# Gate weights of a transformer layer: loaded in fp32 by SyncE and cast by ScalarE instead of loaded with a cast by GpSimd, with part of x1 kept in HBM meanwhile

## The chip, the cores and the metric

The kernel runs on the 8 cores of one Trainium2 chip. Each core computes 2048 of the 16384 tokens (half of one of four sequences) with all the weights, and no core talks to another. The metric is the device time of the slowest core in microseconds (us).

## The reference

One layer: x (4, 4096, 2048) in fp32, attention with a window of 256 keys and 4 sink keys, then a feed-forward block with ternary weights.

```python
x = x + attn(layernorm(x), wq, wk, wv, wo)     # 16 heads, 4 kv heads, head dim 128
h = layernorm(x)                               # of the new x
g = (h @ gate_w.T) * gate_s                    # gate_w (5632, 2048)
u = (h @ up_w.T) * up_s                        # up_w   (5632, 2048)
x = x + ((silu(g) * u) @ down_w.T) * down_s    # down_w (2048, 5632)
```

## The kernel before

A core goes through these stages one after the other. (1) Layer norm, transposes, keys and values. (2) Queries. (3) Attention for 16 query tiles. (4) The output projection (line 671), whose sum with x is kept as `x1_sb` in SBUF: 16 token tiles of 128x2048 in bf16, 4 KB of each partition for a tile. (5) The feed-forward block, for two halves ("spans", `sp`) of 1024 tokens, which is what the change touches.

In each span, `ln2_apply` (lines 626 to 655) scales the eight x1 tiles on ScalarE into one fp32 buffer `xnst2`, TensorE transposes them, and VectorE copies the result to `xn2T`. The gate/up stage (lines 687 to 738) then goes over 44 chunks `i` of 128 intermediate channels. For each it does four groups of 16 matmuls of 512 columns: gate (line 707) and up (713) for the first 512 tokens, then both for the other 512. ScalarE makes silu of the gate sums into `silub` (718), and VectorE multiplies this with the up sums into `h_a`, from chunk 36 on `h_b` (732). The bf16 weights stand in four buffers `gub`: 0 and 1 for gate, 2 and 3 for up, in turn. GpSimd's queue loads both with a cast from fp32 (694, 698), each when the matmuls of two chunks before have left its buffer.

The down stage goes over 44 chunks `ci` of down weights, as 4 blocks `dmg` of 512 output columns with 11 chunks `i4` each. A chunk comes as fp32 by a SyncE DMA into one of two buffers `dnf` (`dn_dma`, 746), ScalarE casts it into one of two `dnb` (`dn_cast`, 755), and 4 x 8 matmuls (777 and 784) use it, with all eight PSUM banks summing over a whole block. At the end of a block VectorE multiplies with the scale `dsb_sb` (796) and adds x1 (802), and SyncE stores 256 KB per tile from one of two buffers `osb` (805). During the first span's down stage `ln2_stats` also makes the statistics of the second span on VectorE and ScalarE.

There is no scheduler: each engine and each DMA queue runs its instructions in the order of the calls of `em`. An instruction waits for semaphores that `emit` derives from what it reads, writes and shares memory with (`alias`). Two rules of `Prog.op` matter. A wait for a DMA semaphore is always for all DMAs that were issued on it so far, and a DMA itself waits until all earlier ones on its semaphore have landed:

```python
            if s in DMA_SEMS:
                v = self.cnt[s]
...
            if inc_sem in DMA_SEMS and self.cnt[inc_sem] > 0:
                if w.get(inc_sem, 0) < self.cnt[inc_sem]:
                    w[inc_sem] = self.cnt[inc_sem]
```

SyncE carries the x loads, `dsb_sb` (739), the down weights and the stores, in this order. While an instruction waits there, all behind it wait too. `dsb_sb` and all the down weights share the semaphore `ds`. The x loads of the output projection (660) use `x2a` and `x2b`, the stores `sa` and `sb`.

Of the kernel before, what the change touches and what calls it, by code (L numbers as in the profile page):

```python
# [15 lines left out]
D = 2048  # L16
# [136 lines left out]
def build_nc(debug=False):  # L153
# [19 lines left out]
    dide = nc.dram_tensor("ide", [128, 128], F32, kind="ExternalInput").ap()  # L173
    dcst = nc.dram_tensor("cst", [128, 4], F32, kind="ExternalInput").ap()
    dout = nc.dram_tensor("out", [TOK, D], F32, kind="ExternalOutput").ap()

    SB_BASE = 16512

    def sb(name, off, shape, dtype):
        import math as _m  # L180
        nb = off + SB_BASE + int(np.prod(shape[1:])) * (
            4 if dtype == F32 else 2)
        assert nb <= 229376, (name, nb)
        return nc.alloc_sbuf_tensor_at(name, shape, dtype,
                                       offset=off + SB_BASE).ap()
# [49 lines left out]
           for i in range(2)]  # L235
    dnf = [sb(f"dnf_{i}", off, [128, D], F32)
           for i, off in enumerate((165376, 177664))]
    osb = [sb(f"osb_{i}", 198144 + 4096 * i, [128, 512], F32)
           for i in range(2)]
    xnst2 = sb("xnst2", 206336, [128, 1024], F32)  # L240
# [33 lines left out]
    r_gub = [Res() for _ in range(4)]  # L274
    r_dnb = [Res(), Res()]
    r_dnf = [Res(), Res()]
    r_osb = [Res(), Res()]
    r_stats = [Res(), Res()]
    r_bst = [Res() for _ in range(4)]
# [378 lines left out]
    for t in range(NT):  # L658
        for half in range(2):
            em("sync", lambda e, t=t, half=half: e.dma_start(  # L660
                out=xbuf2[half],
                in_=dxo[128 * t:128 * t + 128,
                        1024 * half:1024 * half + 1024]),
               writes=[r_xb2[half]],
               alias=(([r_xnT[tt] for tt in range(NBT)] +
                       [r_mk[0], r_mk[1]] + list(r_ex)) if t == 0 else ()),
               sem=("x2a", "x2b")[half])
        for dmg in range(4):
            ob = dmg if t % 2 == 0 else 4 + dmg
            em("tensor", lambda e, t=t, dmg=dmg, ob=ob: [  # L670
                e.matmul(ph(ob), lhsT=aoall[:, hh, 128 * t:128 * t + 128],  # L671
                         rhs=wot_sb[dmg][:, hh, :],
                         start=(hh == 0), stop=(hh == NH - 1))
                for hh in range(NH)][-1],
               reads=[r_ao[t], r_wot[dmg]], writes=[r_pb[ob]])
            em("vector", lambda e, t=t, dmg=dmg, ob=ob: e.tensor_add(
                x1_sb[:, t, 512 * dmg:512 * dmg + 512], ph(ob),
                xbuf2[dmg // 2][:, 512 * (dmg % 2):512 * (dmg % 2) + 512]),
               reads=[r_pb[ob], r_xb2[dmg // 2]], writes=[r_x1[t]],
               alias=([r_kfm, r_vtm, r_qall]  # L680
                      if (t == 0 and dmg == 0) else ()))
        if t < 8:
            ln2_stats(0, t)

    for sp in range(NSPAN):
        for tt in range(8):
            ln2_apply(sp, tt)
        for i in range(IC):
            gsl = i % 2
            usl = 2 + (i % 2)  # L690
            al_g = ([r_wot[0], r_wot[3], r_pt[0], r_pt[1]] +
                    list(r_ex) + list(r_pr)
                    if (sp == 0 and i < 2) else ())
            em("gpsimd", lambda e, i=i, gsl=gsl: e.dma_start(
                out=gub[gsl], in_=dgt[i], max_dma_last_dim=8192),
               writes=[r_gub[gsl]],
               alias=list(al_g) + [r_dnb[gsl]], sem=("ga", "gb")[gsl])
            em("gpsimd", lambda e, i=i, usl=usl: e.dma_start(
                out=gub[usl], in_=dut[i], max_dma_last_dim=8192),
               writes=[r_gub[usl]],  # L700
# [52 lines left out]
        def dn_cast(ci):  # L753
# [3 lines left out]
               reads=[r_dnf[dsl]], writes=[r_dnb[dsl]],  # L757
               alias=([r_gub[dsl]] if ci < 2 else ()))

        dn_dma(0)  # L760
        dn_cast(0)
        dn_dma(1)
        for ci in range(NCH):
# [3 lines left out]
                dn_dma(ci + 2)  # L767
            if ci + 1 < NCH:
                dn_cast(ci + 1)
            if sp == 0 and 4 <= ci < 36 and ci % 4 == 0:  # L770
                ln2_stats(1, (ci - 4) // 4)
            for k in range(4):
# [19 lines left out]
            for tt in range(8):  # L792
                t = 8 * sp + tt
                oslot = tt % 2
                em("vector", lambda e, t=t, tt=tt, dmg=dmg, oslot=oslot:
                   e.tensor_mul(osb[oslot], ph(tt),  # L796
                                dsb_sb[:, 512 * dmg:512 * dmg + 512]),
                   reads=[r_pb[tt], r_dsb], writes=[r_osb[oslot]],
                   alias=([r_gub[2 + oslot]]
                          if (sp == 0 and dmg == 0 and tt < 2) else ()))  # L800
                em("vector", lambda e, t=t, oslot=oslot, dmg=dmg:
                   e.tensor_add(osb[oslot], osb[oslot],
                                x1_sb[:, t, 512 * dmg:512 * dmg + 512]),
                   reads=[r_x1[t]], writes=[r_osb[oslot]])
                em("sync", lambda e, t=t, dmg=dmg, oslot=oslot: e.dma_start(
                    out=dout[128 * t:128 * t + 128,
                             512 * dmg:512 * dmg + 512],
                    in_=osb[oslot]),
                   reads=[r_osb[oslot]], sem=("sa", "sb")[oslot])
# [89 lines left out]
```

How the kernel before makes its waits and increments, by code:

```python
        def run(eng):  # L822
            for fn, waits, inc_sem, inc_n in queue:
                for s, v in waits:
                    eng.wait_ge(sem_handles[s], v)
                if fn is None:
                    continue
                inst = fn(eng)
                if isinstance(inst, list):
                    assert len(inst) == inc_n, (len(inst), inc_n)
                    for i_ in inst:
                        i_.then_inc(sem_handles[inc_sem], 1)
                elif inc_sem is not None:
                    inst.then_inc(sem_handles[inc_sem], inc_n)
```

## Time and profile before

| | us |
|---|---|
| timed runs | 3500.83 and 3778.27, median 3639.55 |
| profiled execution | 3491.5 |
| span of the slowest core in it | 3490.0 |
| spans of its eight cores | 3473.2 to 3490.0 |
| TensorE busy | 2944.2 |
| VectorE busy | 930.4 |
| ScalarE busy | 823.0 |
| GpSimd busy | 106.3 |

All durations below come from the profiled execution. Its time is 1.5 us more than its longest span. The two timed runs are 277 us apart, and the median lies in the middle between them. The cores work independently of each other, and their spans differ by 17 us. PE is TensorE, PEld its weight loads, DVE VectorE, ACT ScalarE, POOL GpSimd and SP SyncE; "SPq" is a DMA that SyncE issues.

### The profile page before, as it was taken

Reading aid. Unit: us, or ns where it says so; the run is one execution under the profiler, and the core shown is the slowest. Engines: PE = TensorE matmul, PEld = TensorE weight load, DVE = VectorE, ACT = ScalarE, POOL = GpSimd, SP = SyncE. Lnnn points to the kernel's source line nnn. Section 1 sums busy time; section 2 is a strip of 40 time slices with the busy share of each in tenths; the row PEclk is TensorE's granted clock in tenths of the full one; section 3 lists DMA queues with packets and bytes.
Section 4 is the critical chain, followed back from the end, with each engine's and each line's share of the span. In section 5 each row is a group of like instructions: output and inputs, shape, how many; then the busy total and the mean of one; then the engine's idle time right before and its main releaser. Section 6 shows DMA issues by size and latency. Waiting matters only on the chain.

```text
span 3490.0 us, 43517 instructions; the slowest of 8 cores (3473.2 to 3490.0 us)
## 1 busy us (share of the span) xinstructions
PE 2944.2 (84%) x13214; PEld 1380.3 (40%) x13472; DVE 930.4 (27%) x1998; ACT 823.0 (24%) x1700; POOL 106.3 (3%) x202
## 2 busy tenths in 40 slices
PE   4999977776669969999998877776999999888776
PEld 2554444444424444444443322224444444322222
DVE  4531268888823121111111011103111111000111
ACT  2420056666622021010111322212101101121111
POOL 0000000000000000000000000000000000000000
PEclk9999977778889969999999998996999999999899
DMA  6212220000052224444443343322444444334332
GB/s 158 97 31 43 37 34 6 8 8 6 6 111 77 79 36 73 79 79 73 78 80 86 120 135 119 121 95 43 80 73 76 81 74 74 96 118 136 121 116 89
DMA packets 63296, 266.19 MB, mean 76 GB/s; under 512 B 7140, under 2 KB 9316, under 8 KB 49252
## 3 DMA queue, kind: packets, MB, share of 16 engines
q0 software_dynamic: 30816, 113.26, 19.7%
q1 hardware_dynamic: 32264, 150.14, 12.9%
q8 instruction: 125, 2.05, 0.2%
q14 instruction: 91, 0.75, 0.1%
HBM read 359.84 MB, written 16.78 MB: 108 GB/s over the span
## 4 chain that ended last, share of the span: by engine, by line
PE 78%; issue 8%; DVE 6%; DMA 5%; ACT 2%; DVEq 0%; ACTq 0%; SPq 0%; POOLq 0%
PE pb L784 18%; PE pb L707 17%; PE pb L713 17%; PE pb L435 6%; PE pb L671 6%; PE pb L508 5%; DVE pb L477 2%; DMA out<-osb 2%; PE pb L394 2%; PE pb L642 2%; PE pb L463 1%; PE pb L376 1%; DMA wot<-wot 1%; PE pb L512 1%; ACT xnst L633 1%
## 5 line engine op out<-in xcount | busy, mean ns | idle before, releaser
L707 PE MATMUL pb<-xn2T,gub 128*128 128x512 bf16 x2760 | 635.0, 380 | 3.3 <-DVE xn2T L650 0.4
L713 PE MATMUL pb<-xn2T,gub 128*128 128x512 bf16 x2758 | 632.1, 379 | 3.1
L784 PE MATMUL pb<-dnb,h_a 128*128 128x512 bf16 x2192 | 539.5, 387 | 82.0 <-PE pb L784 70.5
L707 PEld LDWEIGHTS pb<-xn2T,gub 128*128 128x128 bf16 x2816 | 276.4, 98 | 334.3 <-issue 4.1
L713 PEld LDWEIGHTS pb<-xn2T,gub 128*128 128x128 bf16 x2816 | 275.6, 98 | 332.2
L718 ACT ACTIVATE silub<-pb,gs_sb 128x512 f32<-128x512 f32 x176 | 121.0, 687 | 1079.6 <-PE pb L707 1079.6
L784 PEld LDWEIGHTS pb<-dnb,h_a 128*128 128x128 bf16 x2240 | 202.0, 98 | 420.4 <-issue 228.7
L732 DVE SCALAR_TENSOR_TENSOR h_a<-pb,us_sb,silub 128x512 bf16<-128x512 f32 x144 | 108.2, 751 | 889.6 <-PE pb L713 889.6
L755 ACT CAST dnb<-dnf 128x2048 bf16<-128x2048 f32 x88 | 167.0, 1898 | 661.8 <-PE pb L784 549.8
L508 PE MATMUL pb<-idf,pr 128*128 128x128 f32 x768 | 192.1, 378 | 106.7 <-DVE stats L494 102.4
L671 PE MATMUL pb<-wot,aoall 128*128 128x512 bf16 x1004 | 227.8, 388 | 24.4 <-DMA wot<-wot 23.2
L435 PE MATMUL pb<-xnT,wqb 128*128 128x512 bf16 x1003 | 219.9, 379 | 1.1
L796 DVE TENSOR_TENSOR osb<-pb,dsb_sb 128x512 f32<-128x512 f32 x64 | 44.1, 690 | 565.0 <-PE pb L784 521.3
L508 PEld LDWEIGHTS pb<-idf,pr 128*128 128x128 f32 x768 | 117.1, 194 | 159.5 <-issue 158.4
L671 PEld LDWEIGHTS pb<-wot,aoall 128*128 128x128 bf16 x1024 | 101.7, 100 | 150.4 <-issue 34.8
L517 ACT CAST pt<-pb 128x384 bf16<-128x384 f32 x256 | 122.7, 479 | 142.4 <-PE pb L512 137.5
L486 ACT ACTIVATE ex<-pb,stats 128x388 bf16<-128x388 f32 x256 | 146.2, 571 | 28.2 <-DVE stats L494 18.4
L480 DVE TENSOR_REDUCE stats<-pb 128x1 f32<-128x388 f32 x256 | 144.0, 562 | 27.1 <-DVE pb L477 0.9
L435 PEld LDWEIGHTS pb<-xnT,wqb 128*128 128x128 bf16 x1024 | 100.2, 98 | 120.6
L477 DVE TENSOR_TENSOR pb<-pb,mk 128x388 f32<-128x388 f32 x256 | 143.6, 561 | 2.5 <-DMA mk<-mask 2.3
L784 PE MATMUL pb<-dnb,h_b 128*128 128x512 bf16 x504 | 120.0, 378 | 17.1 <-PE pb L784 16.2
L777 PE MATMUL pb<-dnb,h_a 128*128 128x512 bf16 x64 | 32.7, 556 | 103.9 <-DVE osb L796 78.5
(75 smaller groups left out, 1881.9 us busy)
## 6 DMA issues: line engine op xcount, KB each, us to landing
dnf<-dnt SPq DMA_DIRECT2D x88, 1024.0 KB, 4.9
gub<-gt POOLq DMA_DIRECT2D x88, 512.0 KB, 5.1
gub<-ut POOLq DMA_DIRECT2D x88, 512.0 KB, 5.5
xb<-xo SPq DMA_DIRECT2D x16, 1024.0 KB, 4.9
xb<-xo SPq DMA_DIRECT2D x32, 512.0 KB, 3.8
out<-osb SPq DMA_DIRECT2D x64, 256.0 KB, 2.5
wqb<-wqt POOLq DMA_DIRECT2D x16, 512.0 KB, 6.2
wot<-wot POOLq DMA_DIRECT2D x4, 2048.0 KB, 27.5
```

The lines of the kernel that those rows point to most:

```text
L435: e.matmul(ph(qb), lhsT=wqb[sl][:, dc, :], rhs=xnT[:, dc, HALO + 512 * g:HALO + 512 * g + 512], start=(dc == 0), stop=(dc == DC - 1))
L477: em("vector", lambda e, qi=qi, sbk=sbk: e.tensor_add(ph(sbk)[:, 0:SC_N], ph(sbk)[:, 0:SC_N], mkb[qi % 2]), reads=[r_mk[qi % 2]], writes=[ ...
L480: em("vector", lambda e, sbk=sbk, j=j: e.reduce_max(st_neg[j], ph(sbk)[:, 0:SC_N], AX.X, negate=True), reads=[r_pb[sbk]], writes=[r_bst[j] ...
L486: em("scalar", lambda e, sbk=sbk, j=j: e.activation(exb[j][:, 0:SC_N], ph(sbk)[:, 0:SC_N], AF.Exp, bias=st_neg[j], accum_out=st_sum[j]), r ...
L508: e.transpose(out=ph(tb)[:, 128 * s:128 * s + 128], in_=prb[pslot][:, 128 * s:128 * s + 128], identity=idf)
L517: e.copy(ptb[psl][:, 0:3, j, :], ph(tb)[:, 0:384].rearrange("p (s q) -> p s q", s=3)),
L671: e.matmul(ph(ob), lhsT=aoall[:, hh, 128 * t:128 * t + 128], rhs=wot_sb[dmg][:, hh, :], start=(hh == 0), stop=(hh == NH - 1))
L707: e.matmul(ph(gb), lhsT=gub[gsl][:, dc, :], rhs=xn2T[:, dc, 512 * grp:512 * grp + 512], start=(dc == 0), stop=(dc == DC - 1))
L713: e.matmul(ph(ub), lhsT=gub[usl][:, dc, :], rhs=xn2T[:, dc, 512 * grp:512 * grp + 512], start=(dc == 0), stop=(dc == DC - 1))
L718: em("scalar", lambda e, i=i, gb=gb: e.activation(silub, ph(gb), AF.Silu, scale=gs_sb[:, i:i + 1]), reads=[r_pb[gb], r_misc], writes=[r_silu],
L755: em("scalar", lambda e, dsl=dsl: e.copy(dnb[dsl].rearrange("p k h -> p (k h)"), dnf[dsl]), reads=[r_dnf[dsl]], writes=[r_dnb[dsl]], alias ...
L784: e.matmul(ph(tt), lhsT=h_ap(i, tt), rhs=dnb[dsl][:, k, :], start=(i == 0), stop=(i == IC - 1))
```

## The change

The gate weights no longer come by GpSimd. `g_dma` loads a chunk in fp32 (1 MB) from SyncE into one of two buffers `gf`, and `g_cast` casts it on ScalarE into the same `gub` as before. The load of chunk i+2 and the cast of chunk i+1 are issued ahead of the work on chunk i. The up weights stay as they were.

SBUF has no room for `gf`, so it lies where the first four x1 tiles of the span are. These tiles (0 to 3 and 8 to 11) are stored to a new HBM tensor `x1spill` on SyncE during the output projection. In the down stage each block's 512 columns of them come back into `x1r`, in the same place, by `x1_reload`: four DMAs of 128x512 bf16 (128 KB) on SyncE, all four on one semaphore (`x2a` for blocks 0 and 2, `x2b` for 1 and 3). Block 0 is reloaded ahead of the first down weights, each later one at chunk i4 = 5 of the block before. The output add reads `x1r` for these tiles.

```diff
--- before.py
+++ after.py
@@ -173,6 +173,7 @@
     dide = nc.dram_tensor("ide", [128, 128], F32, kind="ExternalInput").ap()
     dcst = nc.dram_tensor("cst", [128, 4], F32, kind="ExternalInput").ap()
     dout = nc.dram_tensor("out", [TOK, D], F32, kind="ExternalOutput").ap()
+    dx1 = nc.dram_tensor("x1spill", [TOK, D], BF16, kind="Internal").ap()
 
     SB_BASE = 16512
 
@@ -235,6 +236,11 @@
            for i in range(2)]
     dnf = [sb(f"dnf_{i}", off, [128, D], F32)
            for i, off in enumerate((165376, 177664))]
+    gf = [[sb(f"gf_{s}{j}", 75264 + 32768 * s + 8192 * j, [128, D], F32)
+           for j in range(2)] for s in range(2)]
+    x1r = [[sb(f"x1r_{s}{j}", 75264 + 32768 * s + 4096 * j,
+               [128, 4, 512], BF16) for j in range(2)]
+           for s in range(2)]
     osb = [sb(f"osb_{i}", 198144 + 4096 * i, [128, 512], F32)
            for i in range(2)]
     xnst2 = sb("xnst2", 206336, [128, 1024], F32)
@@ -274,6 +280,9 @@
     r_gub = [Res() for _ in range(4)]
     r_dnb = [Res(), Res()]
     r_dnf = [Res(), Res()]
+    r_gf = [Res(), Res()]
+    r_x1r = [Res(), Res()]
+    r_x1sp = [Res() for _ in range(NT)]
     r_osb = [Res(), Res()]
     r_stats = [Res(), Res()]
     r_bst = [Res() for _ in range(4)]
@@ -679,22 +688,49 @@
                reads=[r_pb[ob], r_xb2[dmg // 2]], writes=[r_x1[t]],
                alias=([r_kfm, r_vtm, r_qall]
                       if (t == 0 and dmg == 0) else ()))
+        if t % 8 < 4:
+            em("sync", lambda e, t=t: e.dma_start(
+                out=dx1[128 * t:128 * t + 128, :], in_=x1_sb[:, t, :]),
+               reads=[r_x1[t]], writes=[r_x1sp[t]], sem="sa")
         if t < 8:
             ln2_stats(0, t)
 
     for sp in range(NSPAN):
         for tt in range(8):
             ln2_apply(sp, tt)
+        def g_dma(i):
+            gsl = i % 2
+            em("sync", lambda e, i=i, gsl=gsl, sp=sp: e.dma_start(
+                out=gf[sp][gsl],
+                in_=dgt[i].rearrange("p c h -> p (c h)")),
+               writes=[r_gf[gsl]],
+               alias=([r_x1[8 * sp + 2 * gsl], r_x1[8 * sp + 2 * gsl + 1]]
+                      if i < 2 else ()),
+               sem=("ga", "gb")[gsl])
+
+        def g_cast(i):
+            gsl = i % 2
+            al = ([r_wot[0], r_wot[3], r_pt[0], r_pt[1]] +
+                  list(r_ex) + list(r_pr) + [r_dnb[gsl]]
+                  if (sp == 0 and i < 2) else
+                  ([r_dnb[gsl]] if i < 2 else []))
+            em("scalar", lambda e, gsl=gsl, sp=sp: e.copy(
+                gub[gsl].rearrange("p c h -> p (c h)"), gf[sp][gsl]),
+               reads=[r_gf[gsl]], writes=[r_gub[gsl]], alias=al)
+
+        g_dma(0)
+        g_cast(0)
+        g_dma(1)
         for i in range(IC):
             gsl = i % 2
             usl = 2 + (i % 2)
+            if i + 2 < IC:
+                g_dma(i + 2)
+            if i + 1 < IC:
+                g_cast(i + 1)
             al_g = ([r_wot[0], r_wot[3], r_pt[0], r_pt[1]] +
                     list(r_ex) + list(r_pr)
                     if (sp == 0 and i < 2) else ())
-            em("gpsimd", lambda e, i=i, gsl=gsl: e.dma_start(
-                out=gub[gsl], in_=dgt[i], max_dma_last_dim=8192),
-               writes=[r_gub[gsl]],
-               alias=list(al_g) + [r_dnb[gsl]], sem=("ga", "gb")[gsl])
             em("gpsimd", lambda e, i=i, usl=usl: e.dma_start(
                 out=gub[usl], in_=dut[i], max_dma_last_dim=8192),
                writes=[r_gub[usl]],
@@ -757,6 +793,18 @@
                reads=[r_dnf[dsl]], writes=[r_dnb[dsl]],
                alias=([r_gub[dsl]] if ci < 2 else ()))
 
+        def x1_reload(d):
+            xsl = d % 2
+            for tt in range(4):
+                em("sync", lambda e, d=d, xsl=xsl, tt=tt, sp=sp: e.dma_start(
+                    out=x1r[sp][xsl][:, tt, :],
+                    in_=dx1[128 * (8 * sp + tt):128 * (8 * sp + tt) + 128,
+                            512 * d:512 * d + 512]),
+                   reads=[r_x1sp[8 * sp + tt]], writes=[r_x1r[xsl]],
+                   alias=([r_gf[0], r_gf[1]] if tt == 0 else ()),
+                   sem=("x2a", "x2b")[xsl])
+
+        x1_reload(0)
         dn_dma(0)
         dn_cast(0)
         dn_dma(1)
@@ -767,6 +815,8 @@
                 dn_dma(ci + 2)
             if ci + 1 < NCH:
                 dn_cast(ci + 1)
+            if i4 == 5 and dmg + 1 < 4:
+                x1_reload(dmg + 1)
             if sp == 0 and 4 <= ci < 36 and ci % 4 == 0:
                 ln2_stats(1, (ci - 4) // 4)
             for k in range(4):
@@ -798,10 +848,15 @@
                    reads=[r_pb[tt], r_dsb], writes=[r_osb[oslot]],
                    alias=([r_gub[2 + oslot]]
                           if (sp == 0 and dmg == 0 and tt < 2) else ()))
-                em("vector", lambda e, t=t, oslot=oslot, dmg=dmg:
-                   e.tensor_add(osb[oslot], osb[oslot],
-                                x1_sb[:, t, 512 * dmg:512 * dmg + 512]),
-                   reads=[r_x1[t]], writes=[r_osb[oslot]])
+                if tt < 4:
+                    xsrc = x1r[sp][dmg % 2][:, tt, :]
+                    xread = r_x1r[dmg % 2]
+                else:
+                    xsrc = x1_sb[:, t, 512 * dmg:512 * dmg + 512]
+                    xread = r_x1[t]
+                em("vector", lambda e, oslot=oslot, xsrc=xsrc:
+                   e.tensor_add(osb[oslot], osb[oslot], xsrc),
+                   reads=[xread], writes=[r_osb[oslot]])
                 em("sync", lambda e, t=t, dmg=dmg, oslot=oslot: e.dma_start(
                     out=dout[128 * t:128 * t + 128,
                              512 * dmg:512 * dmg + 512],
```

Where the instructions go, in the order in which each queue takes them. SyncE at the start of the first span's down stage, before: the load of `dsb_sb` and behind it the down weights.

```order
L739 DMA dsb_sb<-dsb 128x2048 [waits t,v]
L746 DMA dnf_91<-dnt 128x2048 [waits ds,t,v]
L746 DMA dnf_92<-dnt 128x2048 [waits ds]
L746 DMA dnf_91<-dnt 128x2048 [waits ds,s]
L746 DMA dnf_92<-dnt 128x2048 [waits ds,s]
```

The same place now, up to the second reload, which is inside block 0.

```order
L775 DMA dsb_sb<-dsb 128x2048 [waits t,v]
L799 DMA x1r_97<-x1spill 128x512 [waits ga,gb,s,sa,x2a]
L799 DMA x1r_97<-x1spill 128x512 [waits sa,x2a] x3
L782 DMA dnf_91<-dnt 128x2048 [waits ds,t,v]
L782 DMA dnf_92<-dnt 128x2048 [waits ds]
...
L782 DMA dnf_92<-dnt 128x2048 [waits ds,s]
L799 DMA x1r_98<-x1spill 128x512 [waits ga,gb,s,sa,x2b]
L799 DMA x1r_98<-x1spill 128x512 [waits sa,x2b] x3
L782 DMA dnf_91<-dnt 128x2048 [waits ds,s]
```

Four reloads stand between `dsb_sb` and the first `dnf`, and four between two `dnf` of the block; each waits for `x2a` or `x2b`, the semaphore of the reload before it.

ScalarE at the start of the first span's gate/up stage, before: the sixteen scalings of `ln2_apply`, then the 88 silus, then the casts of down weights.

```order
L633 ACTIVATE xnst_95<-x_55,stats 128x1024 [waits s,t,v] x15
L718 ACTIVATE silub<-pb,gs_sb 128x512 [waits c,s,t,wo3]
L718 ACTIVATE silub<-pb,gs_sb 128x512 [waits c,s,t,v] x87
L755 CAST dnb_89<-dnf_91 128x2048 [waits ds,ga,t]
```

The same place now.

```order
L642 ACTIVATE xnst_103<-x_55,stats 128x1024 [waits s,t,v] x15
L717 CAST gub_85<-gf_93 128x2048 [waits ga,s,t,v,wo0,wo3]
L717 CAST gub_86<-gf_94 128x2048 [waits gb,s,t,v,wo0,wo3]
L754 ACTIVATE silub<-pb,gs_sb 128x512 [waits c,s,t,wo3]
L754 ACTIVATE silub<-pb,gs_sb 128x512 [waits c,s,t,v]
L717 CAST gub_85<-gf_93 128x2048 [waits ga,s,t]
L754 ACTIVATE silub<-pb,gs_sb 128x512 [waits c,s,t,v] x2
```

Two casts stand ahead of the first silu, and then one ahead of each pair; a cast waits for its load (`ga` or `gb`) and for TensorE (`t`) to have left the buffer.

## Rows read from the trace of the kernel before

**Rows 1.** The chain that ended last: share of the span by engine.

```profile
PE 78%; issue 8%; DVE 6%; DMA 5%; ACT 2%; DVEq 0%; ACTq 0%; SPq 0%; POOLq 0%
```

**Rows 2.** Busy time by stage, core 6; the window's length is the first number after it.

```profile
core 6: us, PE busy (x) PEld busy (x) DVE busy (x) ACT busy (x) POOL busy (x), PEclk, DMA share, GB/s
...
1286.00:1895.00 609.00, 605.83 (x2759) 275.77 (x2814) 66.31 (x89) 61.76 (x89) 44.39 (x84) 1.00 0.44 73
1895.00:2358.00 463.00, 350.72 (x1396) 129.40 (x1421) 62.09 (x79) 118.23 (x135) 0.53 (x1) 0.92 0.36 121
...
2413.00:3022.00 609.00, 605.83 (x2760) 275.71 (x2815) 66.13 (x89) 61.75 (x89) 44.38 (x84) 1.00 0.44 73
3022.00:3490.00 468.00, 345.71 (x1382) 127.01 (x1408) 44.13 (x65) 83.50 (x44) 0.00 (x0) 0.91 0.35 119
```

**Rows 3.** Costliest groups: busy us, mean ns of one, idle before it and its releaser.

```profile
L718 ACT ACTIVATE silub<-pb,gs_sb 128x512 f32<-128x512 f32 x176 | 121.0, 687 | 1079.6 <-PE pb L707 1079.6
...
L755 ACT CAST dnb<-dnf 128x2048 bf16<-128x2048 f32 x88 | 167.0, 1898 | 661.8 <-PE pb L784 549.8
```

**Rows 4.** Timeline at the first gate/up stage's start: start, duration, instruction, idle before.

```profile
1282.68 1.24 ACT L633 ACTIVATE xnst<-x,stats 128x1024 f32<-128x1024 bf16 x1 [2.45 <-PE pb L642]
...
1284.31 1.94 PE L642 MATMUL pb<-idf,xnst 128*128 128x128 f32 x8 [1.78 <-ACT xnst L633]
...
1286.46 4.88 PE L707 MATMUL pb<-xn2T,gub 128*128 128x512 bf16 x15 [0.22 <-DVE xn2T L650]
```

**Rows 5.** Timeline at the first down stage's start.

```profile
1895.81 0.33 SPq L739 DMA_DIRECT2D dsb_sb<-dsb  x1
...
1901.43 80.35 SPq L746 DMA_DIRECT2D dnf<-dnt  x12
1906.37 1.90 ACT L755 CAST dnb<-dnf 128x2048 bf16<-128x2048 f32 x1 [13.31 <-DMA dnf<-dnt]
...
1908.63 3.57 PE L777 MATMUL pb<-dnb,h_a 128*128 128x512 bf16 x8 [12.95 <-ACT dnb L755]
```

**Rows 6.** DMA issues: KB each, median us from issue to landing.

```profile
dnf<-dnt SPq DMA_DIRECT2D x88, 1024.0 KB, 4.9
...
xb<-xo SPq DMA_DIRECT2D x32, 512.0 KB, 3.8
out<-osb SPq DMA_DIRECT2D x64, 256.0 KB, 2.5
...
mk<-mask SPq DMA_DIRECT2D x16, 194.0 KB, 2.4
```

**Rows 7.** Timeline in block 1 of the first down stage, around ci = 16.

```profile
2059.53 24.20 SPq L746 DMA_DIRECT2D dnf<-dnt  x4
...
2064.53 1.90 ACT L755 CAST dnb<-dnf 128x2048 bf16<-128x2048 f32 x1 [5.08 <-DMA dnf<-dnt]
...
2073.80 1.90 ACT L755 CAST dnb<-dnf 128x2048 bf16<-128x2048 f32 x1 [2.42 <-PE pb L784]
...
2081.59 1.89 PE L784 MATMUL pb<-dnb,h_a 128*128 128x512 bf16 x8 [0.26 <-PE pb L784]
```

**Rows 8.** Timeline in block 0 of the first down stage, around ci = 5.

```profile
1945.21 1.90 ACT L755 CAST dnb<-dnf 128x2048 bf16<-128x2048 f32 x1 [5.76 <-PE pb L784]
...
1953.78 1.90 ACT L755 CAST dnb<-dnf 128x2048 bf16<-128x2048 f32 x1 [0.44 <-PE pb L784]
...
1971.07 1.89 PE L784 MATMUL pb<-dnb,h_a 128*128 128x512 bf16 x8 [0.26 <-PE pb L784]
```

**Rows 9.** The output stores, line 805: time from issue to landing.

```profile
DMA to landing us min/median/max: 2.4/2.5/5.6
```

**Rows 10.** Timeline of the output projection, VectorE from tile 8 to tile 9.

```profile
1132.20 0.69 DVE L676 TENSOR_TENSOR x<-pb,xb 128x512 bf16<-128x512 f32 x1 [2.76 <-PE pb L671]
1135.58 0.69 DVE L676 TENSOR_TENSOR x<-pb,xb 128x512 bf16<-128x512 f32 x1 [2.69 <-PE pb L671]
1139.11 0.69 DVE L676 TENSOR_TENSOR x<-pb,xb 128x512 bf16<-128x512 f32 x1 [2.83 <-PE pb L671]
```

## The prediction

> **What bounds the kernel now.** I read the chain of waits first. TensorE holds 78% of it, "issue" 8%, and the DMAs 5% [rows 1], so a change pays where it takes idle time from TensorE, and costs where it adds some. Next I cut the span into stages [rows 2]. The gate/up stage, which is the one the change rewrites, takes 609.0 us in each half of the tokens. TensorE is busy for 605.83 of them at a granted clock of 1.00 (its upper level, 2.4 GHz). The stage has 44 x 64 = 2816 matmuls, so one goes by every 609.0 / 2816 = 0.216 us, and only 609.0 - 605.83 = 3.2 us of the stage are idle. The gate weights come from a GpSimd DMA there, and TensorE does not wait for them. So there is nothing to win inside this stage beyond 2 x 3.2 = 6.4 us, whichever queue brings the weights.
>
> The down stage is different: 463 and 468 us, of which TensorE is busy 351 and 346. At its entry there is a chain with TensorE idle: the load of `dsb` is issued at 1895.81, the first load of down weights only at 1901.43 (it waits for `dsb`, which has the same semaphore), its cast runs at 1906.37, and the first matmul at 1908.63 [rows 5]. TensorE has been out of work since 1895.7, so whatever goes between the first two issues on SyncE's queue is paid in full. That is where I look for the price of the change.
>
> **The change part by part.**
>
> *Gate loads from SyncE, cast by ScalarE (removes 88 GpSimd DMAs, adds 88 SyncE DMAs and 88 casts).* A ScalarE cast of the same shape takes 1.90 us, 88 would be 167 us [rows 3]. In one round of 609.0 / 44 = 13.84 us ScalarE then has 2 x 0.69 (silu) + 1.90 = 3.3 us of work. The cast of chunk i+1 stands ahead of both silus of chunk i; it waits for the gate matmuls of chunk i-1, which are finished 3.45 us (16 x 0.216) before that chunk ends, so it is over about 1 us before chunk i begins, and the first silu of chunk i is due 3.45 us after that. The fp32 tile of chunk i+2 is asked for when the cast of chunk i is over, two rounds (27.7 us) before its own cast; a load of 1 MB lands in 4.9 us [rows 6]. Price 0, hidden by the matmuls. If that cover were gone, TensorE would wait 1.90 us x 88 = 167 us, but the margins are ten microseconds and more.
>
> *First cast of each half.* `g_cast(0)` stands behind the sixteen ScalarE scalings of `ln2_apply`. The last of these ends at 1282.68 + 1.24 = 1283.92, so the cast runs to about 1285.9; the last transposes end at 1286.25 and the first gate matmul starts at 1286.46 [rows 4]. It fits with half a microsecond to spare. Bounds: 0 and 1.9 us per half; I take 0, which is the row's own margin. The load for it is free to start when the first two tiles have been scaled, some 40 us earlier, and GpSimd's `ut` loads only come earlier than before.
>
> *Spill of x1 (8 stores of 512 KB on SyncE's queue).* The store of tile t waits for VectorE's fourth add of that tile, and the two x loads of tile t+1 are now behind it. In the stretch where VectorE has least else to do, the fourth add of a tile is at 1132.20, the first add of the next at 1135.58 and the second at 1139.11 [rows 10]. A load issued at 1132.20 + 0.69 + two issues of 0.33 = 1133.6 lands 3.8 us later [rows 6], at 1137.4; the first add slips by 1.8 us, ends at 1138.1 and the second is on time. TensorE alternates between two sets of four banks and does not see it. Price 0. The first four tiles have VectorE busy with statistics anyway, and have more room.
>
> *The reload ahead of the down stage.* Four loads of 128 KB share the semaphore x2a, and each waits for the one before, so three landings pass before the first load of down weights is issued. No row has a 128 KB load of 1 KB lines. The nearest are the mask (194 KB, 2.4 us) and the output stores (256 KB, 2.5 us) [rows 6]; I take 2.4. If the first reload runs beside the `dsb` load, the fourth is issued at 1896.1 + 0.3 + 3 x 2.5 = 1903.9 and the down weights at 1904.3, which is 2.9 us later than 1901.43. If it lands only behind `dsb` (1 MB, which by rows 5 takes to 1901.3), it is 1901.8, then 1904.3, 1906.7, and the down weights go at 1907.2: 5.8 us later. The row on `dsb` and `dnf` shows that a 1 MB load fills this queue for 5 us, so I take nearly the late end, 5.3 us with the fourth reload's bytes in front of the weights: per half 5.3, together 10.6 us. The bound below is 2 x 2.9 = 5.8. For the bound above I take the slowest output store, 5.6 us [rows 9], for each landing: 0.7 + 3 x 5.7 - 5.3 = 12.5 per half, 25 in all.
>
> The Trainium skill, in "DMA: Bandwidth & Descriptors" under "Queues, rings and completion order", says that each DMA engine takes the descriptors of one ring in order, and that the semaphore write lands only after every earlier write of that engine. By that rule the first reload cannot be seen before `dsb` has landed, and the two entries cost 11.6 us; if it did not hold, 5.8. No row of this trace has a small load right behind a large one, so it is not decided here.
>
> *The three reloads inside each down stage.* They stand at i4 = 5 between two loads of down weights. In the tightest place, the second block of the first half, the load in front of them goes at 2059.53 and the next one would go at 2066.5, after a cast. The first reload of this group may also land behind the 1 MB load in front: 2059.9 + 5.2 + 0.5, then two of 2.5, gives 2070.6, and the next weights go at 2071.0, 4.5 us late. They land at 2076.2, the cast that waits for them (now at 2073.80) ends at 2078.1, and TensorE wants it at 2081.59 [rows 7]. So 3.5 us are left. In the other five places the chain waits for TensorE: the cast in front is at 1945.21, the next at 1953.78, and the weights behind the reload are wanted at 1971.07 [rows 8], where by the same sum they are cast by 1967. Price 0. With L for one landing beside the 1 MB load, the cast of rows 7 ends at 2067.6 + 3L, so TensorE starves from L = 4.6 us; that of rows 8 from 5.3 us. With L = 5.6 this is 2.9 us in one place and 0.9 in five, 7 us together.
>
> *The rest.* The output adds read 128x512 bf16 as before. The last block has no reload. The sum is 0 + 0 + 0 + 10.6 + 0 = 10.6 us. The profiled execution took 3491.5 us (span 3490.0 and 1.5 around it), so I forecast 3502. The two timed runs, 3500.83 and 3778.27, lie far apart, and their median of 3639.55 is the middle between them; my time is to be read beside the profiled execution and the lower of the two.
>
> **The rivals.**
>
> *Reload landings are slow (slower than the forecast, 0.20).* Each small load takes 4 to 5.6 us as the slowest store did: 25 us at the entries and 7 in the middles, +32, or 3523. For it: three dependent landings in a row, 24 times over, with all eight cores reading. Against: the median of the stores is 2.5. To be 2% slower (70 us) each landing would have to take about 7.5 us: entries 2 x 18, middles about 5 or 6 x 8.
>
> *Nothing lands on the path, and the stage's idle is recovered (0.11).* The reload runs beside `dsb` (+5.8) and the 3.2 us of idle per gate/up stage go: -0.6, or 3491. For it: fewer DMAs with cast. Against: that idle is at the stage's start, where the first matmuls run below full clock, and no row puts it down to a weight load.
>
> *The clock (slower, 0.05).* In the gate/up stage the granted clock is 1.00 while ScalarE is busy 62 of 609 us; with the casts it is 145. If TensorE were granted only the 0.92 of the down stage [rows 2], the two stages would take 1218 x (1/0.92 - 1) = 106 us more, 3608 in all. The place is the steady gate/up rounds, the condition a granted clock below 0.98 there. Against: in the down stage the clock is low because the stage has gaps, and between gaps its matmuls keep one pace with the same casts running.
>
> **How the numbers follow.** The forecast case (+3 to +20 us) has 0.62, slow landings 0.20, the recovered idle 0.11, the clock 0.05; 0.02 is left for a gain I have no mechanism for. A change under 2% is about what a measurement of this kernel cannot tell from none. The first three cases are all within 2%. Faster than 2% gets 0.02; slower the clock's 0.05 and 0.02 of the slow landings; the same 0.91. The range goes from the recovered idle at 3490 over the slow landings with both bounds (3502 - 10.6 + 32 + 2 x 1.9 = 3527), and since timed runs lay up to 9 us above the profiled one and part of the clock case should be held, to 3560.
>
> **What would show it.** Right: the gate/up windows stay at 609 us at a clock of 1.00, with a PE row of the same mean; 88 new casts of 1.9 us on ScalarE that nobody on TensorE waits for; from the last up matmul to the first down matmul 18 us instead of 13; the casts in the down stage at 8.56 us again some chunks after each reload. Wrong: a gate/up window shorter than 605 or longer than 615 us, TensorE waiting for `gub`, a TensorE gap in the middle of a down block, or reload landings above 4.6 us.

## The result, and the profile after

Over 11 runs the changed kernel has a median of 3518.04 us (the least 3514.2), the kernel before over 10 runs 3500.4 us (the least 3495.84). The ratio is 1.0049, with a 95% interval of 1.0037 to 1.0061: some 17 us slower. The 3778.27 us that stood behind the first median of before was a disturbed execution, and the ratio leaves such ones out. The profiled execution took 3517.04 us, with a slowest span of 3515.2 us (core 3).

The costliest groups of the changed kernel, to be read beside [rows 3]:

```profile
L743 PE MATMUL pb<-xn2T,gub 128*128 128x512 bf16 x2816 | 639.6, 380 | 0.0
...
L754 ACT ACTIVATE silub<-pb,gs_sb 128x512 f32<-128x512 f32 x176 | 121.1, 688 | 929.0 <-PE pb L743 929.0
...
L717 ACT CAST gub<-gf 128x2048 bf16<-128x2048 f32 x88 | 166.2, 1891 | 0.0
...
L827 PE MATMUL pb<-dnb,h_a 128*128 128x512 bf16 x64 | 32.6, 555 | 122.8 <-DVE osb L846 80.2
```

The 88 new casts take 1.89 us each and nobody waits for them: the gate matmuls have no idle time before them. The windows by stage (columns as in [rows 2]) say the same of the gate/up stage, and show where the time is instead:

```profile
1286.00:1895.00 609.00, 609.00 (x2816) 275.71 (x2814) 66.01 (x88) 138.02 (x132) 22.19 (x42) 1.00 0.42 109
1895.00:2366.00 471.00, 346.48 (x1409) 126.68 (x1408) 57.97 (x74) 117.20 (x134) 0.00 (x0) 0.91 0.36 121
...
3035.00:3515.00 480.00, 347.71 (x1410) 126.86 (x1408) 44.16 (x65) 83.56 (x44) 0.00 (x0) 0.91 0.36 121
```

Gate/up still takes 609.0 us at a granted clock of 1.00. Before, TensorE's busy time was 605.83 there with records of 2759 of its 2816 matmuls, so 57 were missing from the trace. With all 2816 there is no idle time. The trace of before has this too, on another core: in the 600 us from 1290 on, core 6 has 2727 records and 597.10 us busy, and core 1 this:

```profile
1290.00:1890.00 600.00, 600.00 (x2781) 272.02 (x2780) 65.31 (x87) 61.05 (x88) 44.40 (x84) 1.00 0.45 74
```

My 3.2 us of idle did not exist. The down stages are 471 and 480 us where they were 463 and 468. The timeline at their start, against [rows 5], and then the same place in the second half:

```profile
1895.34 0.33 SPq L775 DMA_DIRECT2D dsb_sb<-dsb  x1
...
1895.98 11.84 SPq L799 DMA_DIRECT2D x1r<-x1spill  x4
...
1908.02 5.98 SPq L782 DMA_DIRECT2D dnf<-dnt  x2
1913.79 1.90 ACT L791 CAST dnb<-dnf 128x2048 bf16<-128x2048 f32 x1 [21.19 <-DMA dnf<-dnt]
1916.05 2.29 PE L827 MATMUL pb<-dnb,h_a 128*128 128x512 bf16 x5 [20.83 <-ACT dnb L791]
...
3054.89 1.90 ACT L791 CAST dnb<-dnf 128x2048 bf16<-128x2048 f32 x1 [22.12 <-DMA dnf<-dnt]
3057.15 3.15 PE L827 MATMUL pb<-dnb,h_a 128*128 128x512 bf16 x7 [21.77 <-ACT dnb L791]
```

The bracket of the matmul row is the gap: TensorE idles 20.83 and 21.77 us on core 3, where it idled 12.95 and 12.51 on core 6 of before (the slowest core each time). The four reloads take 11.84 us on SyncE's queue between the first issue and the end of the last, and the down weights go 12.68 us after `dsb` instead of 5.62. SyncE's own waits and the landings of the reloads:

```profile
SPq L880 <- DMA x1r<-x1spill: 72.3, 24, 5.4
```

```profile
DMA to landing us min/median/max: 2.1/2.8/5.8
```

The largest landing, 5.8 us, is that of the first reload at the entry, the one right behind `dsb`. A closer view of core 3's entry gives its issue and that of the second reload, which waits for its landing:

```profile
1895.98 0.33 SPq L799 DMA_DIRECT2D x1r<-x1spill  x1
...
1901.84 0.33 SPq L799 DMA_DIRECT2D x1r<-x1spill  x1
```

In all 16 entries (8 cores, 2 halves) the first reload lands 0.3 to 0.5 us after `dsb` and never before it, 4.4 to 5.8 us after its own issue. The next two reloads are issued 2.6 us apart as a mean (2.2 to 3.8).

In the row of SyncE's waits (`L880`), 24 waits, 3 for each of 8 reloads, hold SyncE for 72.3 us. 18 of them are inside blocks. There they are hidden, as the timeline of the tightest place, ci = 16, shows beside [rows 7]:

```profile
2066.83 0.33 SPq L782 DMA_DIRECT2D dnf<-dnt  x1
...
2067.51 10.76 SPq L799 DMA_DIRECT2D x1r<-x1spill  x4
...
2078.41 14.74 SPq L782 DMA_DIRECT2D dnf<-dnt  x3
...
2083.57 1.90 ACT L791 CAST dnb<-dnf 128x2048 bf16<-128x2048 f32 x1 [3.20 <-PE pb L834]
...
2091.09 1.89 PE L834 MATMUL pb<-dnb,h_a 128*128 128x512 bf16 x8 [0.34 <-PE pb L834]
```

The cast of chunk 18 starts at 2083.57 and TensorE reaches that chunk at 2091.09 without a wait.

To compare all kernels I added up five things from the timelines of all eight cores, both halves, as means over the cores: the entry gaps; the long pauses (defined below, with e10); the six block ends, from the last matmul of a block to the first of the next block's second group; the block interiors, which are the rest of the eight blocks, behind each one's first group, and hold the long pauses; and the output projection, from its first matmul to the first transpose after it.

| kernel | ratio (95%) | entry gaps | long pauses | block ends | block interiors | output projection |
|---|---|---|---|---|---|---|
| before | 1 | 26.0 | 0.5 | 100.8 | 754.3 | 253.9 |
| before, second profile (e5) | – | 26.2 | 1.4 | 104.6 | 753.8 | 252.0 |
| changed | 1.0049 (1.0037 to 1.0061) | 38.7 | 7.2 | 106.3 | 758.8 | 249.9 |
| e1 gate path alone | 1.0008 (0.9989 to 1.0028) | 25.8 | 6.8 | 104.2 | 759.2 | 251.2 |
| e2 spill and reload alone | 1.0040 (1.0025 to 1.0055) | 38.9 | 1.1 | 106.7 | 752.9 | 250.3 |
| e3 reload ahead of dsb | 1.0023 (1.0012 to 1.0034) | 26.7 | 5.4 | 104.4 | 757.2 | 249.7 |
| e4 one reload DMA | 1.0016 (1.0005 to 1.0026) | 27.3 | 7.2 | 103.6 | 757.7 | 250.0 |
| e6 no reloads in blocks | 1.0046 (1.0028 to 1.0064) | 38.5 | 6.7 | 106.4 | 758.1 | 249.6 |
| e7 own semaphores | 0.9954 (0.9937 to 0.9971) | 16.3 | 1.3 | 106.6 | 747.3 | 252.3 |
| e8 e7 and four output buffers | 0.9821 (0.9798 to 0.9844) | 16.8 | 1.3 | 72.0 | 749.8 | 252.1 |
| e9 eight reload DMAs | 1.0182 (1.0162 to 1.0203) | 54.2 | 6.2 | 104.5 | 783.8 | 249.7 |
| e10 extra wait on TensorE | 1.0066 (1.0053 to 1.0080) | 38.1 | 1.4 | 103.8 | 750.8 | 251.1 |

### The profile page after: what moved, and what is told of

Same layout as the page of the kernel before. It is cut to its first block, busy times and chain, and to the rows that moved or that the text cites. A ratio compares the mean times of both kernels' runs of the same rounds, so it can differ in the third digit from the quotient of the medians.

```text
span 3515.2 us, 44101 instructions; the slowest of 8 cores (3491.0 to 3515.2 us)
## 1 busy us (share of the span) xinstructions
PE 2967.1 (84%) x13472; PEld 1381.2 (39%) x13472; DVE 930.1 (26%) x1998; ACT 980.8 (28%) x1788; POOL 59.8 (2%) x114
## 4 chain that ended last, share of the span: by engine, by line
PE 77%; issue 8%; DMA 6%; DVE 6%; ACT 2%; DVEq 0%; SPq 0%; ACTq 0%; POOLq 0%
PE pb L834 18%; PE pb L743 17%; PE pb L749 17%; PE pb L444 6%; PE pb L680 6%; PE pb L517 4%; DVE pb L486 2%; DMA out<-osb 2%; PE pb L403 2%; PE pb L651 2%; PE pb L472 1%; DMA dnf<-dnt 1%; PE pb L385 1%; ACT xnst L642 1%; PE pb L521 1%
## 5 line engine op out<-in xcount | busy, mean ns | idle before, releaser
L517 PE MATMUL pb<-idf,pr 128*128 128x128 f32 x768 | 192.8, 379 | 107.8 <-DVE stats L503 103.8
L717 ACT CAST gub<-gf 128x2048 bf16<-128x2048 f32 x88 | 166.2, 1891 | 0.0
```

What stands on the lines that cost most here:

```text
L517: e.transpose(out=ph(tb)[:, 128 * s:128 * s + 128], in_=prb[pslot][:, 128 * s:128 * s + 128], identity=idf)
L717: em("scalar", lambda e, gsl=gsl, sp=sp: e.copy(gub[gsl].rearrange("p c h -> p (c h)"), gf[sp][gsl]), reads=[r_gf[gsl]], writes=[r_gub[gsl ...
```

## The experiments

**e1: the gate path alone.** No spills, no reloads. The first four tiles of each half add the x1 of the tile four further on.

```diff
-        if t % 8 < 4:
-            em("sync", lambda e, t=t: e.dma_start(
-                out=dx1[128 * t:128 * t + 128, :], in_=x1_sb[:, t, :]), ...)
...
-        x1_reload(0)
...
-                    xsrc = x1r[sp][dmg % 2][:, tt, :]
+                    xsrc = x1_sb[:, t + 4, 512 * dmg:512 * dmg + 512]
```

> The changed kernel without spills and reloads: gate weights by SyncE in fp32 and cast by ScalarE as in the changed kernel, but the first four x1 tiles are not kept (their output adds take the x1 of the tile four further on, so half of the output has a wrong residual). Theory A (the price is SyncE's queue at the entry of the down stage, the gate path is free): ratio to the kernel before 1.000, within 0.001; 13 us between the last up matmul and the first down matmul. Rival B (the fp32 gate loads and the ScalarE casts cost something themselves, by DMA traffic): ratio 1.003 to 1.005, with that gap still 13 us.

Measured: 1.0008, with an interval that holds 1.000 and ends at 1.0028. The entry gaps are 13.2 and 12.6 us. So the gate path is not the main price, and rival B falls in the form I gave it. By the traces it is not free either: 6.8 us of long pauses are here, and the interiors are 759.2 us as in the changed kernel. The time of this run alone, 3 us more with an interval that holds zero, does not show that.

**e2: spill and reload alone.** The gate weights come by GpSimd as before, and the reloads wait for the last use of the x1 tiles, in whose place they land, in place of `gf`.

```diff
-        def g_dma(i):
...
-            if i + 1 < IC:
-                g_cast(i + 1)
+            em("gpsimd", lambda e, i=i, gsl=gsl: e.dma_start(
+                out=gub[gsl], in_=dgt[i], max_dma_last_dim=8192),
+               writes=[r_gub[gsl]],
+               alias=list(al_g) + [r_dnb[gsl]], sem=("ga", "gb")[gsl])
```

> The kernel before with the changed kernel's spills and reloads, but with its own gate loads by GpSimd; the output is complete. Theory A: all of the loss is here, ratio 1.004 to 1.005, with an entry gap of 19 to 21 us in each half. Rival B: ratio 1.000 to 1.002.

Measured: 1.0040, entry gaps 20.0 and 18.9 us, as theory A had it (14 us of the 17). The entry in its timeline is that of the changed kernel:

```profile
1896.75 0.33 SPq L752 DMA_DIRECT2D dsb_sb<-dsb  x1
1897.34 11.38 SPq L776 DMA_DIRECT2D x1r<-x1spill  x4
1908.92 11.15 SPq L759 DMA_DIRECT2D dnf<-dnt  x3
1914.92 1.90 ACT L768 CAST dnb<-dnf 128x2048 bf16<-128x2048 f32 x1 [20.91 <-DMA dnf<-dnt]
```

**e3: the first reload ahead of dsb.**

```diff
-        em("sync", lambda e: e.dma_start(out=dsb_sb, in_=ddsb), ...)
...
         x1_reload(0)
+        em("sync", lambda e: e.dma_start(out=dsb_sb, in_=ddsb), ...)
         dn_dma(0)
```

> The changed kernel with the first reload of each half issued ahead of the load of dsb, so that it runs beside the last gate/up matmuls. Theory A: the entry gap goes back from 20 us to 13 in each half, 13 us of the 17 return, ratio 1.001. If the later blocks lose by themselves (longer waits at the block ends, seen in the trace of the changed kernel as 17 to 21 us where before it was 16 to 18), 4 to 8 us stay: ratio 1.001 to 1.002. Rival B: ratio stays at 1.003 or more.

Measured: 1.0023, entry gaps 13.5 and 13.2 us: 12 us of gap are gone, and the ratio falls by 0.0026, 9 us. The reload runs while TensorE does its last gate/up matmuls. Without `dsb` in front, the second reload goes 2.2 to 3.0 us after the first in all 16 entries, where it was 4.5 to 5.9 in the changed kernel. 8 us against the kernel before stay, more than the 4 us of ratio 1.001 that I wanted.

**e4: one DMA per reload.**

```diff
-            for tt in range(4):
-                em("sync", ... out=x1r[sp][xsl][:, tt, :],
-                    in_=dx1[128 * (8 * sp + tt):..., 512 * d:512 * d + 512]), ...)
+            em("sync", ... out=x1r[sp][xsl],
+                in_=dx1[1024 * sp:1024 * sp + 512,
+                        512 * d:512 * d + 512].rearrange(
+                            "(t p) h -> p t h", p=128)), ...)
```

> The changed kernel with each reload as one DMA of 512 KB in place of four chained ones of 128 KB. Theory A (three chained landings are the price): SyncE no longer waits for a reload, the first down weights go when dsb has landed; the 512 KB in front of them cost 1 to 2 us, so the entry gap is 14 to 15 us and the ratio 1.001 to 1.002. Rival C (the bytes and the 1 KB lines are the price, not the chain): the gap stays at 18 us or more, ratio 1.004.

Measured: 1.0016, entry gaps 13.7 and 13.6 us. The same bytes in the same 1 KB lines, in the same place of the queue, cost 1.3 us in both halves together when they are one DMA, and 12.7 when they are four in a chain. Rival C falls: the chain of landings was the price.

```profile
1894.43 0.33 SPq L775 DMA_DIRECT2D dsb_sb<-dsb  x1
1895.07 0.38 SPq L798 DMA_DIRECT2D x1r<-x1spill  x1
1900.51 18.26 SPq L782 DMA_DIRECT2D dnf<-dnt  x4
```

The down weights go 6.08 us after `dsb`; SyncE waits for `dsb` alone.

**e5: the kernel before, once more** (no edit).

> The kernel before, profiled once more, as a measure for the parts of the loss outside the entries: block ends (three per half, 101 us together in the first profile, 106 in the changed kernel) and block interiors (754 and 759 us). If these 5 us each come from the change, the second profile of before shows 101 and 754 again, within 1.5. If they are spread from execution to execution, one of them is 3 us or more higher here. The entry gaps are 13.2 and 12.8 us in any case.

Measured: block ends 104.6, entry gaps 13.2 and 13.0, slowest span 3494.0. The block ends were 100.8 in the first profile, so 4 of the 5 to 6 us by which they seemed to have grown are spread between executions of one kernel. The block interiors, 753.8 us, are as in the first profile (754.3), and 758.8 in the changed kernel: that part comes with the change.

**e6: no reloads inside the blocks.** Blocks 1 to 3 add the x1 columns of block 0 for the first four tiles.

```diff
-            if i4 == 5 and dmg + 1 < 4:
-                x1_reload(dmg + 1)
```

> The changed kernel without the three reloads inside each down stage (the first four tiles of blocks 1 to 3 add the x1 columns of block 0, so their residual is wrong there). Theory A (those reloads stand in slack): nothing changes against the changed kernel, ratio 1.0035 to 1.005, entry gaps 20 and 19 us. Rival D (they delay the down weights enough to cost at the block ends): the block ends lose 5 us of their 106, ratio 1.002 to 1.003.

Measured: 1.0046, block ends 106.4, entry gaps 19.6 and 18.9. Nothing changes: these reloads are hidden, and rival D falls.

**e7: own semaphores, on the kernel before.**

```diff
-        em("sync", lambda e: e.dma_start(out=dsb_sb, in_=ddsb), ...)
...
-               sem="ds")
+               sem=("da", "db")[dsl])
...
         dn_dma(0)
         dn_cast(0)
         dn_dma(1)
+        em("sync", lambda e: e.dma_start(out=dsb_sb, in_=ddsb), ...)
```

> The kernel before with its entry wait taken away: dsb is loaded behind the first two loads of down weights, which have a semaphore of their own for each of the two buffers, so no cast waits for the load behind it. If the entry gap of 13 us is the wait for dsb plus a load plus a cast, it falls to 8 to 10 us in each half, and block ends get 1 us shorter each: ratio 0.996 to 0.998. If three loads in flight slow the first one down to the old landing time, the ratio is 1.000.

Measured: 0.9954, entry gaps 8.7 and 7.6 us. The two loads and `dsb` go within a microsecond, and the first cast starts 5.86 us after the first issue:

```profile
1900.04 0.81 SPq L744 DMA_DIRECT2D dnf<-dnt  x2
1900.99 0.33 SPq L761 DMA_DIRECT2D dsb_sb<-dsb  x1
1905.90 1.90 ACT L753 CAST dnb<-dnf 128x2048 bf16<-128x2048 f32 x1 [8.62 <-DMA dnf<-dnt]
```

The block ends did not get shorter (106.6 us), so that part of the expectation was wrong.

**e8: e7 and four output buffers.**

```diff
-    osb = [sb(f"osb_{i}", 198144 + 4096 * i, [128, 512], F32)
-           for i in range(2)]
+    osb = [sb(f"osb_{i}", 198144 + 2048 * i, [128, 512], F32)
+           for i in range(4)]
...
-                oslot = tt % 2
+                oslot = tt % 4
```

> As e7, and four output buffers of 2 KB per partition in place of two, in the same memory, with a store semaphore each. If the block ends (16.8 us each, six of them, and two last ones at the end of a half) are bounded by waits for stores of 2.5 us, VectorE takes 8 x 1.4 us = 11 us there, and about 5 us go at each of eight places: ratio 0.984 to 0.988. If the bound is the down weights behind the stores, at most 1 us goes at each: ratio 0.994 or more.

Measured: 0.9821 (0.9798 to 0.9844), median 3436.72 us, a little more gained than expected. The first three block ends take 12.0 us each, where e7 had 18.0, and all six 72.0 us where e7 had 106.6. TensorE's waits for VectorE there, first in e7 and then in e8 (total us, times, longest):

```profile
PE pb L777 <- DVE osb L796: 86.0, 48, 5.0
```

```profile
PE pb L778 <- DVE osb L797: 45.8, 48, 1.6
```

The block ends were bounded by waits for stores, not by the down weights behind them. This version beats both kernels, by 1.8% and 2.3% (1.0049 / 0.9821 = 1.023).

**e9: eight chained DMAs per reload.**

```diff
-            for tt in range(4):
+            for th in range(8):
+                tt, c = th // 2, 256 * (th % 2)
```

> The changed kernel with each reload as eight chained DMAs of 64 KB in place of four of 128 KB: four more landings for the same bytes. Theory A with the slack sums of the prediction: a landing of 2.4 us each gives an entry gap of 19.4 + 4 x 2.4 = 29 us (32 us over the kernel before in both halves), and seven chained landings inside a block (5.7 + 6 x 2.4 = 20 us) are more than the 13.9 and 15.8 us that the slack holds, so TensorE now also waits 4 to 6 us for a cast in the middle of each of the first three blocks: 26 us more. Ratio 1.015 to 1.019. If the slack inside the blocks is larger than I reckoned, only the entries pay: ratio 1.010 to 1.012. If bytes and not landings count: ratio 1.005.

Measured: 1.0182. The entry gaps are 27.1 and 27.0 us, 1.9 us for each landing added (expected 2.4). The interiors grow from 759 to 784 us, 4.2 in each of six places. Around ci = 5, on core 3:

```profile
1964.83 17.43 SPq L801 DMA_DIRECT2D x1r<-x1spill  x8
...
1982.40 14.55 SPq L782 DMA_DIRECT2D dnf<-dnt  x3
...
1987.66 1.90 ACT L791 CAST dnb<-dnf 128x2048 bf16<-128x2048 f32 x1 [15.05 <-PE pb L836]
1989.91 1.89 PE L836 MATMUL pb<-dnb,h_a 128*128 128x512 bf16 x8 [1.96 <-ACT dnb L791]
```

```profile
PE pb L836 <- ACT dnb L791: 34.8, 12, 5.7
```

The down weights go 17.6 us after the first reload, 1.8 past the slack of 15.8, and TensorE waits 1.96 us for a cast in the middle of the block. The row above has all such waits of that core: 12, with 34.8 us together and 5.7 at most. The changed kernel has 6 there already, with 10.9 us together and 2.8 at most, so the longer chains add 6 waits and 24 us. The reckoning of the slack is borne out from both sides. In the changed kernel the weights go 9.5 to 12.5 us after the first reload in all 48 places (six in each of eight cores), which fits. Here it is 16.1 to 21.8, which does not.

**e10: TensorE gets a wait back.** The long pauses are these. Between two groups of eight down matmuls TensorE pauses 0.26 us. In the changed kernel about a quarter of these pauses are 0.29, 0.35 or 0.43 us. Two pieces of the timeline of core 4 from the first down stage, the kernel before and then the changed one; the bracket is the pause:

```profile
1935.30 1.89 PE L784 MATMUL pb<-dnb,h_a 128*128 128x512 bf16 x8 [0.26 <-PE pb L784]
1937.44 1.89 PE L784 MATMUL pb<-dnb,h_a 128*128 128x512 bf16 x8 [0.26 <-PE pb L784]
```

```profile
1933.22 1.89 PE L834 MATMUL pb<-dnb,h_a 128*128 128x512 bf16 x8 [0.29 <-PE pb L834]
...
1939.65 1.89 PE L834 MATMUL pb<-dnb,h_a 128*128 128x512 bf16 x8 [0.26 <-PE pb L834]
1941.96 1.89 PE L834 MATMUL pb<-dnb,h_a 128*128 128x512 bf16 x8 [0.43 <-PE pb L834]
```

"Long pauses" in the table is what those between 0.27 and 0.46 us have above 0.26.

```diff
-                   reads=xres + [r_gub[gsl]], writes=[r_pb[gb]])
+                   reads=xres + [r_gub[gsl], r_gf[gsl]], writes=[r_pb[gb]])
```

> In all kernels with gate loads by SyncE, a quarter of the pauses of 0.26 us between groups of eight down matmuls are 0.29 to 0.43 us instead, 4 to 5 us over both halves; in the kernels with gate loads by GpSimd nearly all are 0.26. The one difference on TensorE's own queue is a wait less at each gate group (for ga or gb). Here the changed kernel gets this wait back (it is over before it is asked for). Theory E (it hangs on how TensorE's instruction stream lies in memory, shifted by those 176 waits): the longer pauses go or move, ratio lower by 0.001, down to 1.003 or 1.004. Rival F (something that runs beside, such as the new SyncE and ScalarE work): the pauses stay as they are, though no such work runs in the down stage.

Measured: the pauses go, 7.2 to 1.4 us, and the interiors get shorter, 758.8 to 750.8, of which the pauses are 5.8. That fits theory E and speaks against rival F, since the work on SyncE and ScalarE is the same; it does not show that the place of the instructions is the cause. But the ratio rises to 1.0066, since my edit had a price that I had denied. At the first chunk of each half the wait for `ga` also covers the load of chunk 2, which is issued only behind the first cast:

```profile
1278.18 21.55 SPq L703 DMA_DIRECT2D gf<-gt  x3
1283.54 6.20 PE L743 MATMUL pb<-xn2T,gub 128*128 128x512 bf16 x16 [4.93 <-DMA gf<-gt]
```

That is some 5 us per half (5.2 as a mean over cores and halves). 10 in and 5.8 out make +4 us, or 1.0061, and the measured value has this inside its interval.

## Why the prediction was right or wrong

**The bound and the place: right.** Gate/up kept its 609.0 us, the casts are hidden, and the loss is where the prediction looked for it, between `dsb` and the first down weights. e2 gives nearly the whole loss with the gate path left as it was, and e3 and e4 take it away in two different ways.

**The size: 3502 forecast, 3518 measured, 10.6 us of change against 17.** The time lies in the range. Two steps failed, the base and the sum.

*The base.* I added the change to the profiled execution, 3491.5 us. The median of before came out at 3500.4 with more runs, and its fastest run at 3495.84. Some 9 of the 16 us between forecast and result are this, and not the change. It also means that 3502 read as hardly any change against the median of before, while the change costs 17.

*The sum "0 + 0 + 0 + 10.6 + 0".* Three of its terms were mis-sized:

1. *The entry, 5.3 us per half.* It is 6.4 as a mean over the cores, and 7.9 and 9.3 on the slowest one. The down weights are issued 6.0 us later than before as a mean (11.5 us after `dsb` instead of 5.4), and they take 0.3 us longer from there to their cast. Of my two positions of the first reload, the one behind `dsb` is the true one: it lands 0.3 to 0.5 us after `dsb` in 16 of 16 entries. That path gave 5.8, and I had no ground to go below it. I also set the landing at 2.4 us, where the reloads behind the first are issued 2.6 apart, and left out that an issue right after another takes 0.64 us and not 0.33. The rival of slow landings, 12.5 us per half at 5.6 us each, was not reached: only the first of each chain takes so long.
2. *The gate path, "price 0".* It costs 4.5 to 5.0 us in the block interiors, by the long pauses, in a place where none of its instructions run. (The pauses alone are 5.7 to 6.7 us more; the rest of the interiors is a little shorter, and no run shows why.) I looked only at the waits of the gate/up stage. The trace of before has the long pauses in one of 16 cases (8 cores, 2 halves), and shows nothing of what brings them. What brings them stays open. In the times this term stands only beside others: e1 has 3 us with zero in its interval, and e3 and e4 keep 8 and 5.6 us of loss when the entries are back to 0.7 and 1.3 above before.
3. *The spill, "price 0".* The output projection takes 250.0 us as a mean over the seven kernels of the table with spills, and 252.3 over the five profiles without (before twice, e1, e7, e8), 2.3 us less. The ranges, 249.6 to 251.1 and 251.2 to 253.9, touch. TensorE's wait for `wot` there is 18.9 us as a mean over the cores against 23.0 and 21.2 in the two profiles of before. That the x loads, now held back behind the spill, leave the queues to `wot` is an argument; no run tests it.

Against the mean of the two profiles of before, the entries are 12.6 us longer, the interiors 4.8, the block ends 3.6 and the output projection is 3.1 shorter. That is some 18 us. The spans of the cores are 18.2 us longer as a mean in these profiles, and the timed runs have 17. Whether the 3.6 us of block ends belong to the change is not shown: the two profiles of one kernel differ by 3.8 there, and e7, which has neither spill nor reload nor the new gate path, has 106.6 us, as much as the changed kernel.

**The reloads inside blocks, price 0: right,** by e6, and e9 shows that the slack ends where it was reckoned to end. The sign "reload landings above 4.6 us" was set too low: the first reload of a chain, beside the load in front, takes up to 5.7 us to land, and no gap follows, because all three landings would have to be that long.

**The rival of recovered idle** fell at its root: the 3.2 us of idle were missing records. **The clock** stayed at 1.00 in the gate/up windows, with ScalarE busy 138 of 609 us.

The Trainium skill, in "DMA: Bandwidth & Descriptors" under "Queues, rings and completion order", states the ring order by which I had 11.6 us for both entries, and 5.8 without it. The trace agrees with it: the first reload landed behind `dsb` in 16 of 16 entries, and the mean of both entries is 12.7 us.

## What to carry to other kernels

DMAs that share a semaphore in a kernel like this one run one after the other, and hold up everything behind them on their queue. Count the landings in a chain, not the bytes: the same 512 KB at two places cost 1.3 us as one DMA each, 12.7 as four and 28 as eight. Count the first landing as that of the large load in front of it. Add a price to the median of several timed runs, and not to one profiled execution. Before placing a transfer on a queue, look up the instant at which the busiest engine runs out of work, and put nothing between it and the transfer it waits for. When a heavy stage has no idle time, look at its edges: here a shorter entry wait (e7) and two more output buffers (e8) gained 1.8% together, where the new path for the weights lost 0.5%.

## What the runs showed of the hardware

A small load behind a large one on SyncE's queue landed only after it: the first reload 0.3 to 0.5 us after `dsb`, 4.4 to 5.8 us after its issue, against 2.1 to 3.0 us from its issue where `dsb` did not stand in front (e3).

The length of TensorE's pauses between groups depends on something other than the work around it. Per core and half, the long pauses add up to about 3.6 us or to about nothing, seldom to anything between: 16 of 16 are long in the changed kernel, 15 of 16 in e1, 1 of 16 in the kernel before, 3 of 16 in its second profile, and 3 of 16 in e10, where the down stage's instructions are those of the changed kernel and only waits in the gate/up stage are added. The price can be read inside one kernel: in e3 the interiors of a half take 379.4 and 379.9 us (first and second half, 7 and 5 cores) where the pauses are long, and 375.7 and 375.6 (1 and 3 cores) where they are not. As the same kernel has both levels in different cores, it is not the program alone. Where the instruction stream lies, and how it is fetched, would fit, but no run shows it; the cause stays open.
